# Two stages of a graph-attention and mixture-of-experts kernel rearranged: softmax scaling and a cast on ScalarE, expert tiles made of two halves

### Which function is being tuned?

```python
def gnn(h, adj, W, a):
    Wh = h @ W
    e = leaky_relu((Wh @ a1)[:, :, None] + (Wh @ a2)[:, None, :], 0.2)
    e = where((adj > 0) | eye, e, -inf)
    return elu(softmax(e, -1) @ Wh)

def ffn(x):                                   # x: 16384 rows of 128
    probs = softmax(x @ Wr + br); top_p, top_idx = top_k(probs, 2)
    weights = top_p / top_p.sum(-1, keepdims=True)
    xe = layernorm(x) * ln_g[e] + ln_b[e]     # for each expert e of 8
    y = gelu(xe @ W1[e] + b1[e]) @ W2[e] + b2[e]
    return (weights * take(y, top_idx)).sum()

x = x + gnn(layernorm(x), adj, W, a)
x = x + ffn(layernorm(x))
```

### What was edited?

In the first half the division of the softmax by its row sums moves from after the attention product (VectorE, out of PSUM) to before the transposes (ScalarE, four scalings in place), the ELU reads the product in PSUM, and the float16 cast of the high part goes from VectorE to ScalarE, one slot earlier. In the second half a tile is two halves of 256 rows, each with an expert of its own; the lists are padded to 256, and the fixed number of tiles falls from 71 to 68 (135 halves, rounded up to pairs).

```diff
-NT = (PAIRS + E * (TP - 1)) // TP
-TABW = (NT + 3) // 4 * 4
+TH = TP // 2
+NH = (PAIRS + E * (TH - 1)) // TH
+NT = (NH + 1) // 2
+TABW = (NH + 3) // 4 * 4
...
                 if group(g):
-                    act.wait_ge(s_hp, g + 1)
-                    act.activation(ex[:, q, :, :], hp[:, q, :, :], ACT.Exp).then_inc(s_ex, 1)
+                    act.wait_ge(s_att_ps, g + 1)
+                    act.activation(ex[:, q, :, :], ps_att, ACT.Exp).then_inc(s_ex, 1)
...
+                g, q = s + 1, (k + 1) % 2
+                if group(g):
+                    act.wait_ge(s_rsm, g + 1)
+                    act.nop(nofuse=True)
+                    for b in range(GB):
+                        last = act.activation(p[:, q, b, :], p[:, q, b, :], ACT.Copy, scale=rsm[:, q, b:b + 1])
+                    last.then_inc(s_pn, 1)
+                g, q, kg = s - 2, k % 2, (k + 2) % 4
+                if group(g):
+                    act.wait_ge(s_xn, g + 1)
+                    if since(g, 4):
+                        act.wait_ge(s_scat[kg], (g - kg) * 32)
+                    hi = row_out[:, kg, :, 0:D // 2].bitcast(F16)
+                    act.copy(hi[:, :, 0:D - 1], xn[:, q, :, 0:D - 1]).then_inc(s_xn_hi, 1)
...
-                if group(s):
-                    dve.wait_ge(s_rsm, s + 1)
-                    dve.wait_ge(s_att_ps, s + 1)
-                    dve.tensor_tensor(hp[:, q, :, :], ps_att, spread(rsm[:, q, :], [128, GB, D], 2),
-                                      ALU.mult).then_inc(s_hp, 1)
...
-                    dve.tensor_copy(hi[:, :, 0:D - 1], xn[:, q1, :, 0:D - 1]).then_inc(s_xn_hi, 1)
...
+                if group(s + 1):
+                    dve.wait_ge(s_p, s + 2)
+                    dve.reciprocal(rsm[:, q1, :], sm[:, q1, :]).then_inc(s_rsm, 1)
...
-                    dve.scalar_tensor_tensor(x1[:, of(s), :], hp[:, q, :, :], 0.0, x1[:, of(s), :],
+                    dve.scalar_tensor_tensor(x1[:, of(s), :], ps_att, 0.0, x1[:, of(s), :],
                                              ALU.max, ALU.add).then_inc(s_x1, 1)
...
                 g, q = s + 1, (k + 1) % 2
                 if group(g):
-                    pe.wait_ge(s_p, g + 1)
+                    pe.wait_ge(s_pn, g + 1)
                     if since(g, 1):
                         pe.wait_ge(s_pT, g)
                     transposes(ps_pT, p, q).then_inc(s_pT_ps, 1)
...
                     if since(g, 1):
-                        pe.wait_ge(s_hp, g)
+                        pe.wait_ge(s_x1, g)
...
                     for c in range(HC):
-                        v = bass.ds(e * H + c * 128, 128)
-                        pe.matmul(ps_up[:, c, :], w1h[:, v], rT[:, kr, 0, :], start=True, stop=False)
-                        pe.matmul(ps_up[:, c, :], w1h[:, v], rT[:, kr, 1, :], start=False, stop=False)
-                        last = pe.matmul(ps_up[:, c, :], w1l[:, v], rT[:, kr, 0, :], start=False, stop=True)
+                        for n, e in enumerate(es):
+                            v, w = bass.ds(e * H + c * 128, 128), slice(n * TH, (n + 1) * TH)
+                            pe.matmul(ps_up[:, c, w], w1h[:, v], rT[:, kr, 0, w], start=True, stop=False)
+                            pe.matmul(ps_up[:, c, w], w1h[:, v], rT[:, kr, 1, w], start=False, stop=False)
+                            last = pe.matmul(ps_up[:, c, w], w1l[:, v], rT[:, kr, 0, w], start=False, stop=True)
```

More of the change, by code:

```diff
@@ L160, in program @@
         yw = w_stage[:, RB:RB + YB, :].rearrange("p k (c d) -> p k c d", c=TC)
+        first = sb("first", [128, TC])
         w_sel = sb("w_sel", [128, RB, TC])
@@ L205, in program @@
         s_rtot = sem("s_rtot")
-        s_hp = sem("s_hp")
+        s_pn = sem("s_pn")
         s_ex = sem("s_ex")
@@ L368, in _ @@
             sp.wait_ge(s_tab, 1)
-            no_pair = pad[:, :].rearrange("p (c r) -> p c r", c=1).to_broadcast([128, TP // 128, ROW])
+            no_pair = pad[:, :].rearrange("p (c r) -> p c r", c=1).to_broadcast([128, TH // 128, ROW])
             for e in range(E):
                 n_e = sp.value_load(tabs[0:1, 2 * TABW + e:2 * TABW + e + 1], min_val=0, max_val=B * N)
-                sp.dma_start(rows_d[bass.ds(n_e + e * CAP, TP), :].rearrange("(c p) r -> p c r", p=128),
+                sp.dma_start(rows_d[bass.ds(n_e + e * CAP, TH), :].rearrange("(c p) r -> p c r", p=128),
                              no_pair).then_inc(s_pads, 16)
-            sp.dma_start(rows_d[E * CAP:E * CAP + TP, :].rearrange("(c p) r -> p c r", p=128),
+            sp.dma_start(rows_d[E * CAP:E * CAP + TH, :].rearrange("(c p) r -> p c r", p=128),
                          no_pair).then_inc(s_pads, 16)
@@ L381, in _ @@
             rows_h = rows_d.bitcast(F16)
+            row_regs = [sp.alloc_register(f"sp_row{n}") for n in range(4)]
             def load_rows(t, k):
[L384 to L387, removed]
+                if k % 2 == 0:
+                    sp.load(row_regs, tabs[0:1, bass.ds(t * 2, 4)])
+                rows = [sp.snap(row_regs[k % 2 * 2 + n], min_val=0, max_val=E * CAP) for n in range(2)]
+                for n, r in enumerate(rows):
+                    sp.dma_start(meta_in[:, k, n * TC // 2:(n + 1) * TC // 2, :],
+                                 rows_d[bass.ds(r, TH), D:ROW].rearrange("(c p) r -> p c r", p=128)).then_inc(s_meta_in[k], 16)
+                for n, r in enumerate(rows):
+                    sp.dma_start_transpose(rT[:, k, :, n * TH:(n + 1) * TH], rows_h[bass.ds(r, TH), 0:2 * D])\
+                        .then_inc(s_rT[k], 16)
             for k in range(RB):
@@ L722, in slot @@
                     r = Chain(dve, s_root, (s + 3) * 8, 8)
-                if group(s):
-                    dve.wait_ge(s_p, s + 1)
-                    dve.reciprocal(rsm[:, q, :], sm[:, q, :]).then_inc(s_rsm, 1)
                 if roots:
@@ L760, in slot @@
                 if group(g):
-                    dve.wait_ge(s_xn, g + 1)
-                    if since(g, 4):
-                        dve.wait_ge(s_scat[kg], (g - kg) * 32)
                     hi, lo = (row_out[:, kg, :, n * D // 2:(n + 1) * D // 2].bitcast(F16) for n in range(2))
-                    dve.tensor_copy(hi[:, :, 0:D - 1], xn[:, q1, :, 0:D - 1]).then_inc(s_xn_hi, 1)
                 if roots:
@@ L854, in _ @@
             dve.tensor_copy(tabs[:, 2 * TABW:], ps[0:1, 7, 0:E])
-            c(dve.tensor_scalar(til_i[:, :], ps[:, 7, 0:E], TP - 1.0, None, ALU.add))
-            c(dve.tensor_scalar(til_i[:, :], til_i[:, :], TP.bit_length() - 1, None, ALU.logical_shift_right))
+            c(dve.tensor_scalar(til_i[:, :], ps[:, 7, 0:E], TH - 1.0, None, ALU.add))
+            c(dve.tensor_scalar(til_i[:, :], til_i[:, :], TH.bit_length() - 1, None, ALU.logical_shift_right))
             c(dve.tensor_copy(til[:, :], til_i[:, :]))
             c(dve.tensor_tensor_scan(t0[:, 1:], til[:, :], zero8[:, :], 0.0, ALU.add, ALU.add))
-            c(dve.tensor_scalar(jump[:, :], til[:, :], -float(TP), float(CAP), ALU.mult, ALU.add))
+            c(dve.tensor_scalar(jump[:, :], til[:, :], -float(TH), float(CAP), ALU.mult, ALU.add))
             c(dve.memset(ef[:, :], 0.0))
-            c(dve.tensor_scalar(rf[:, :], tile_no[:, :], float(TP), None, ALU.mult))
+            c(dve.tensor_scalar(rf[:, :], tile_no[:, :], float(TH), None, ALU.mult))
             for e in range(1, E):
@@ L885, in slot_b @@
                     meta_f = meta_in[:, kr, :, :].bitcast(F32)
-                    dve.wait_ge(s_meta_in[kr], (t - kr) * (16 // RB) + 16)
+                    dve.wait_ge(s_meta_in[kr], (t - kr) * (32 // RB) + 32)
                     if since(t, RB):
@@ L889, in slot_b, with halves @@
                     dve.nop(nofuse=True)
[L890 to L895, removed]
+                    HALVES = [128, 2, TC // 2]
+                    c_t = spread(code[:, bass.ds(t * 2, 2)], HALVES, 2)
+                    def halves(ap):
+                        return ap.rearrange("p (n c) -> p n c", n=2)
+                    dve.tensor_tensor(halves(first[:, :]), halves(meta_f[:, :, 1]), c_t, ALU.is_equal).then_inc(s_sel, 1)
+                    dve.wait_ge(s_sel, 3 * t + 1)
+                    dve.tensor_tensor(y_idx[:, kr, :], meta_f[:, :, 0], first[:, :], ALU.add)
+                    dve.tensor_tensor(w_sel[:, kr, :], meta_f[:, :, 2], first[:, :], ALU.mult).then_inc(s_sel, 1)
+                    dve.wait_ge(s_sel, 3 * t + 2)
                     dve.tensor_tensor(w_sel[:, kr, :], w_sel[:, kr, :], meta_f[:, :, 3], ALU.add).then_inc(s_sel, 1)
@@ L906, in slot_b @@
                 if tile(t):
-                    if k == 0:
-                        dve.load(e_regs, tabs[0:1, bass.ds(t + TABW, RB)])
-                    e = dve.snap(e_regs[k], min_val=0, max_val=E - 1)
+                    if k % 2 == 0:
+                        dve.load(e_regs, tabs[0:1, bass.ds(t * 2 + TABW, 4)])
                     dve.wait_ge(s_down_ps, t + 1)
-                    dve.wait_ge(s_sel, 2 * t + 2)
```

(29 more changed lines are left out.)

### Where does the old version spend its time?

One profiled execution on the slowest core, in us unless ns is written; L12 is line 12 of the kernel. 1 busy time (PEld: TensorE's weight loads), 2 busy tenths in 40 slices (PEclk: granted clock), 3 DMA queues, 4 the chain that ended last, 5 costly groups with the idle time before them and its releaser, 6 DMA issues.

```text
span 887.1 us, 20738 instructions
## 1 busy us (share of the span) xinstructions
PE 668.9 (75%) x5958; PEld 499.6 (56%) x5959; DVE 679.0 (77%) x2336; ACT 549.2 (62%) x1023; POOL 555.2 (63%) x564
## 2 busy tenths in 40 slices
PE   2777777777777776583999999999999999992000
PEld 2566666666666665420577777777777777771000
DVE  5798898989898989864577777777777777771890
ACT  3777676767676766422677777777777777770000
POOL 1007777777777777775277777777777777776000
PEclk9998888888888888555899999999999999996555
DMA  6744111111111111117354544444444454431999
GB/s 193 207 135 121 51 50 50 50 50 48 50 50 54 46 53 50 53 53 164 60 93 99 101 90 98 99 89 101 98 99 91 98 105 98 91 88 42 423 407 284
DMA packets 176418, 94.91 MB, mean 107 GB/s; under 512 B 123080, under 2 KB 164957, under 8 KB 174320
## 3 DMA queue, kind: packets, MB, share of 16 engines
q1 hardware_dynamic: 142448, 51.82, 24.7%
q0 software_dynamic: 17280, 34.13, 12.3%
q10 hardware_dynamic: 16640, 8.39, 3.2%
HBM read 30.76 MB, written 46.74 MB: 87 GB/s over the span
## 4 chain that ended last, share of the span: by engine, by line
issue 26%; POOL 23%; DVE 14%; DMA 11%; PE 11%; ACT 10%; SPq 2%; POOLq 1%; ACTq 0%; DVEq 0%
POOL y_d L471 20%; DMA x<-in_x_dram 7%; ACT arena L535 4%; ACT arena L524 4%; PE ps L1017 3%; POOL rows_d L461 3%; DMA w2l<-y_d 3%; PE ps L951 2%; PE ps L972 1%; DVE st L628 1%; PE ps L974 1%; DVE x L797 1%; DVE row_out L771 1%; DVE x L925 1%; DVE x L927 1%
## 5 line engine op out<-in xcount | busy, mean ns | idle before, releaser
L471 POOL DMA_INDIRECT y_d<-w_stage,y_idx x284 | 292.6, 1030 | 108.5 <-issue 108.2
L461 POOL DMA_INDIRECT rows_d<-row_out,idx x256 | 256.7, 1003 | 113.4 <-issue 91.5
L564 ACT ACTIVATE arena<-ps 128x1024 f32<-128x1024 f32 x142 | 145.0, 1021 | 93.0 <-PE ps L1069 93.0
L1082 PE MATMUL ps<-w2h,arena 128*128 x2272 | 200.2, 220 | 2.0 <-DVE arena L903 2.0
L1082 PE MATMUL ps<-w2l,arena 128*128 x1136 | 196.0, 220 | 0.0
L1082 PEld LDWEIGHTS ps<-w2h,arena 128*128 128x128 f16 x2272 | 177.4, 98 | 19.4 <-issue 2.9
L903 DVE TENSOR_TENSOR arena<-arena 128x1024 f16<-128x1024 f32 x142 | 168.2, 1221 | 12.3 <-ACT arena L568 12.2
L568 ACT CAST arena<-arena 128x1024 f16<-128x1024 f32 x142 | 148.5, 1046 | 8.3
L951 PE MATMUL ps<-ident,arena 128*128 128x128 f32 x384 | 76.0, 332 | 72.6 <-ACT arena L524 38.9
L1067 PE MATMUL ps<-w_stage,w1h 128*128 128x512 f16 x284 | 108.5, 382 | 16.0 <-DMA w_stage<-rows_d 14.6
L1082 PEld LDWEIGHTS ps<-w2l,arena 128*128 128x128 f16 x1136 | 111.5, 98 | 0.1
(11 more groups left out here) (169 smaller groups left out, 1122.6 us busy)
## 6 DMA issues: line engine op xcount, KB each, us to landing
x<-in_x_dram SPq DMA_DIRECT2D x16, 512.0 KB, 3.8
out_dram<-x ACTq DMA_DIRECT2D x16, 512.0 KB, 6.1
y_d<-w_stage,y_idx POOLq DMA_INDIRECT x284
w_stage<-in_L_ffn_W_dram SPq DMA_DIRECT2D x16, 256.0 KB, 5.6
rows_d<-row_out,idx POOLq DMA_INDIRECT x256, 2.3
w1h<-y_d SPq DMA_DIRECT2D x4, 1024.0 KB, 7.7
w1l<-y_d SPq DMA_DIRECT2D x4, 1024.0 KB, 7.6
w2h<-y_d SPq DMA_DIRECT2D x4, 1024.0 KB, 8.0
```

Of the source, the lines that this page charges most:

```text
L461: pool.indirect_dma_start(rows_d[:, :], bass.IndirectOffsetOnAxis(ap=idx[:, kg, n:n + 1], axis=0), row_out[:, kg, n % GB, :], None).then_i ...
L471: pool.indirect_dma_start(y_d[:, :], bass.IndirectOffsetOnAxis(ap=y_idx[:, k, c:c + 1], axis=0), yw[:, k % YB, c, :], None, bounds_check=P ...
L564: act.activation(hid(q)[:, v, :], ps_up[:, v, :], ACT.Gelu, scale=1.0 / WS).then_inc(s_gelu, 1)
L1082: last = pe.matmul(ps_y(q)[:, n, :], part(q)[:, c, n * 128:(n + 1) * 128], w[:, v], start=c == 0 and m == 0, stop=c == HC - 1 and m == 2)
```

### What were the times without the change?

| what | value |
|---|---|
| time, median of three | 893.66 us |
| the profiled execution: its own time, its span in the trace | 889.18 us, 887.1 us |
| busy: TensorE, VectorE, ScalarE, GpSimd | 668.9, 679.0, 549.2, 555.2 us |
| scatters of the first half: number, first and last start | 256, 66.9 us and 414.4 us |
| scatters of the second half | 284 |
| from one scatter's start to the next, 385 to 400 us | 1.27 us |
| ScalarE copy of 128x512 float32 out of PSUM, mean (200 to 280 us) | 0.57 to 0.58 us |
| ScalarE exponential over 128x128 float32, mean (200 to 280 us) | 0.39 us |
| ScalarE idle ahead of that exponential, 32 of them | 16.6 us, ended by VectorE's row maximum |
| granted TensorE clock, 500 to 780 us | 1.00 |

### Faster or slower?

Run time went up by 4.3%.

The changed kernel takes 933.73 us, the median of four runs (926.98 to 936.88), against 894.33 us before. The ratio is 1.0428 with a 95% interval of 1.0373 to 1.0484: 39.4 us slower.

What follows compares the result with a forecast made beforehand. ScalarE was taken to become the front half's limit, about 24.2 us for two groups against 21.7. Sum: 893.7 + 34 (front half) - 16 (fewer tiles) + 1 (more loads) = 912.7 us; predicted 912 us, range 888 to 930.

Steps and rivals of the forecast that it cites:

- Slower, and VectorE's relief worth nothing: Front half: 0.68 and 0.42 us a group leave VectorE, but that does not end the routing slot; chance of slower 0.76.
- The ScalarE work a group, about 2.05 us: Front half, ScalarE's in-order stream: four scalings at about 1.5 us and a cast at about 0.55 us, ahead of the normalisations.
- The term of the first half, +34 us: Attention, normalisation, routing: two groups take 24.2 us against 21.7, +37 us over 15 pairs, taken as +34.
- Some of ScalarE's waits were to absorb a part of the new work: Front half: ScalarE's present waits may absorb part of the added work, so +34 us was taken in place of +37.
- About 0.3 us a slot for TensorE's wait: Front half: TensorE's transposes now wait for the scalings, so about 0.3 us more is spent waiting for the transpose.
- The expert half, -16 + 1 = -15 us: Back half: tiles fall from 71 to 68 at 5.23 us each, -16 us; twice the first-product loads cost +1 us.
- The way to the other side, near 868 us: ScalarE's waits absorb nearly all new work, and GpSimd's 16 scatters bind at about 20.4 us a pair; chance of faster 0.21.

### Why was the prediction wrong?

The main cause of the measured outcome is ScalarE's four scalings a group, put ahead of its normalisations in a stream that closes a loop with TensorE. With the scaling alone put back on VectorE the kernel took 886.6 us, against 933.7; with four ScalarE operations of the same length, which no other engine waits for, added to that kernel it took 933.1. Taking away only TensorE's wait for the scaling left 930.4. No run put the same work at another place in ScalarE's list, so what the place itself costs is not shown.

- **Slower, and VectorE's relief worth nothing: right in direction.** The change takes 0.68 and 0.42 us a group from VectorE; the prediction counted that as no gain, since the slot in which two groups are routed ends on ScalarE's normalisations and the TensorE work behind them. The chain of waits after the change runs there. The relief is not quite nothing by itself: with the scaling left out altogether the kernel took 880.0 us, 8 us less than with it on VectorE, each against the kernel before beside it. In the full change none of that shows.
- **The ScalarE work a group, about 2.05 us: priced too high.** The scalings were taken at 1.5 us and the cast at 0.55. They take 1.17 and about 0.5 us of ScalarE's list.
- **The term of the first half, +34 us: the step that failed, by its size.** It measured +54.5 us in the profiled executions: 12.2 us ahead of the first scatter, 41.1 from the first to the last, 1.2 behind it. The forecast added up ScalarE's work and its idle time for two groups (19.7 + 4.5 = 24.2 us), counted what that is above 21.7 us for 15 pairs, and took 3 us off.
  - A pair of groups went from 22.2 to 25.2 us over eleven pairs, +3.0 and not +2.5. ScalarE's work in it was not the part that was too small: by its busy share (an estimate) it is 18.3 us where a pair took 23.95 us and 19.1 us where it took 26.2. The idle time was: it had been 6.1 us before, the forecast had 4.5, and it came to 5.6 and 7.1 us. That 24.2 us comes near the 23.95 of the faster pairs is in part luck, as the work priced too high made up for idle time priced too low; with the measured 1.17 and 0.5 us the same sum gives 23.4 us, an estimate.
  - The four pairs of 23.95 us lie where the granted TensorE clock was 0.85, the three of 26.2 us where it was 0.72. At the lower level two score products, which lie in the loop, take 1.71 us in place of 0.91. The forecast said nothing of the clock, and so kept that of before (0.83 in the same stretch). With the ScalarE work alone added the pair grew by 3.2 us, for 2 x 1.17 = 2.3 us of work, while the clock fell from about 0.87 to 0.65 and 0.71. That the clock makes the rest was not isolated.
  - The 12.2 us ahead of the first scatter, in the slots that fill the pipeline, had no term. The first scatter starts at 66.9 us in the kernel before and 67.2 with the half tiles alone, at 72.9 with the cast on ScalarE too, at 79.1 with the scaling as well. The six earliest row maxima span 47.0 us before (19.73 to 66.69) and 58.7 after (20.17 to 78.82): 2.3 us more a slot, for 1.17 + 0.5 us more of ScalarE's work. Why it is more than the work is not shown. Of the cast's 5.7 us there, 3.2 are left at the last scatter of the first half (415.0 and 418.2 us), and in the medians of the two kernels nothing of it shows.
  - Some of ScalarE's waits were to absorb a part of the new work, and 3 us were taken off for it. Over the eleven pairs they absorbed nothing, as the idle times above show.
- **About 0.3 us a slot for TensorE's wait: the row agrees, the model does not.** ScalarE's idle time ahead of its copy of the transposed exponentials is 0.24 us in the two slots of the chain, and 0.40 on average over six from 200 to 280 us. But the wait's price does not add up with that of the work: against no scaling at all (13.8 us faster than the kernel before) the wait with one 0.29 us operation costs 18.8 us, the work without the wait 51.6 us, and both together 53.2 us. Two lists that close one loop share its length.
- **The expert half, -16 + 1 = -15 us: half of it.** Three tiles less at 5.27 us are 15.8 us, and the half tiles alone shortened the stretch by 6.6 us only, and the kernel by 5.0 us. A tile grew from 5.27 to 5.41 us on average, so 68 tiles lost 9 us and not 1. Of this, 24 products of 256 columns start every 0.109 us where 12 of 512 started every 0.215: 2.62 in place of 2.58 us, 0.04 us a tile. The Trainium skill, "TensorE: Matmul & The Clock Gate", section "Wait — 56ns, not 53.3ns?", states a fixed 2.5 ns for each product on top of its columns at the higher clock; 12 more of them would be 0.03 us by that, an estimate, and the trace agrees. About 2.4 us went once, in two tiles of 5.71 and 7.22 us near the start. In the two tiles looked at behind 600 us, the rest lies in the products of the second matrix, which are as many as before: they take 2.82 and 2.87 us (600.30 to 603.12, 605.74 to 608.61) where those of a tile before took 2.69 (599.91 to 602.60). Why stays open.
- **The way to the other side, near 868 us.** It supposed that ScalarE takes up the work for nothing. Not even with the scaling left out did the kernel fall below 875 us.

In sum the prediction of 912.7 us was short by 20 us in the first half and by about 8 in the second, and the profiled execution lies some 9 us further from that of before than the medians do.

### What carries over to other kernels?

Work moved off the busiest engine is worth only what the chain gives back, and it is charged where it lands: look for the loop that the receiving engine closes with another one, and count the moved work at its full price in every turn of that loop, also in the turns that fill the pipeline, even if nobody waits for its result; here it cost more than that price. Idle time of the receiver is no room as long as it is the loop's own waiting: here ScalarE was busy for 60.4 of 80 us with the scaling on VectorE, and 1.17 us more a group still cost 45 us. Whether work outside the loop would have been free, no run here tried. And an experiment that is to take work away should be checked in the timeline: shrinking an operation from 128 columns to one left two thirds of it.

### What did the runs show of the hardware?

- The granted TensorE clock fell as ScalarE's list grew longer. In the windows of 120 to 280 us it was 0.87 and 0.88 with the scaling on VectorE, and 0.65 and 0.71 with 1.17 us of unrelated ScalarE work a group added; TensorE's busy time in those 80 us was about the same (58.1 to 62.2 us in all four), but for about 13% fewer products. The two levels show in one kernel within 12 us: the same two products take 1.71 us at 204.37 and 0.86 us at 215.75.
- The four runs of the changed kernel spread over 10 us, 926.98 and 931.17 us at mean clocks of 0.843 and 0.842, 936.29 and 936.88 at 0.825. The kernel before spread over 2 us beside them.
